# An expert pass's outputs: one VectorE instruction in place of ScalarE's copy and GpSimd's addition

## The edit

ScalarE's `outputs_copy` goes, and so does GpSimd's addition. VectorE gets `outputs`, one instruction that reads the bank, multiplies by the probability, adds the residual rows and writes `y_out`. It stands between the fourth and the fifth `low_part` of a pass, and once behind the last pass. GpSimd keeps the small multiplication ahead of its DMA; it counts a semaphore of its own now. The load of the next b2 waits for the residual rows (`x_rows_ready`) where it waited for GpSimd's addition.

```diff
             def next_b2(e):
-                sp.wait_ge(y_added, last[e] + 1)
+                sp.wait_ge(x_rows_ready, last[e] + 1)
...
-            def outputs_copy(w):
-
-                act.wait_ge(parts_used, PARTS * w + PARTS)
-                act.wait_ge(rows_sent, 16 * w + 16)
-                act.wait_ge(sorted_sent, 16 * NB)
-                act.wait_ge(x_rows_ready, w + 1)
-                act.activation(y_out, bank[:, Y_BANK, :], ACT.Identity, scale=x_rows_w[:, D:D + 1]).then_inc(y_copied, 1)
...
                         for n in range(1, 4):
                             split_high(e, w, n)
-                        outputs_copy(w)
                         for n in range(4, 6):
                             split_high(e, w, n)
...
-            outputs_copy(bounds[NE])
...
+            def outputs(w):
+
+                dve.wait_ge(sorted_sent, 16 * NB)
+                dve.wait_ge(rows_sent, 16 * w + 16)
+                dve.wait_ge(parts_used, PARTS * w + PARTS)
+                dve.wait_ge(x_rows_ready, w + 1)
+                dve.scalar_tensor_tensor(out=y_out, in0=bank[:, Y_BANK, :], scalar=x_rows_w[:, D:D + 1],
+                                         in1=x_rows_w[:, 0:D], op0=ALU.mult, op1=ALU.add).then_inc(y_copied, 1)
...
-                        for n in (1, 2, 3, 4, 5, 7):
+                        for n in range(1, 4):
+                            low_part(e, w, n)
+                        outputs(w)
+                        for n in (4, 5, 7):
                             low_part(e, w, n)
...
+            outputs(bounds[NE])
...
-                        pool.wait_ge(x_rows_ready, w + 2)
+                        pool.wait_ge(pool_step, w + 1)
                         pool.wait_ge(y_copied, w + 2)
-                        pool.tensor_tensor(y_out, y_out, x_rows_w[:, 0:D], ALU.add).then_inc(y_added, 1)
-                        pool.wait_ge(y_added, w + 2)
-                        pool.tensor_tensor(rstd, m_half, m_half, ALU.mult)
+                        pool.tensor_tensor(rstd, m_half, m_half, ALU.mult).then_inc(pool_step, 1)
```

More of the change, by code:

```diff
@@ L329, in perceiver_layer @@
         h_lo_ready = [sem(f"h{p}_lo_ready") for p in range(2)]
-        y_copied, y_added, rows_sent = sem("y_copied"), sem("y_added"), sem("rows_sent")
+        y_copied, pool_step, rows_sent = sem("y_copied"), sem("pool_step"), sem("rows_sent")
         sorted_sent, prob_ready = sem("sorted_sent"), sem("prob_ready")
@@ L1134, in _ @@
             dve.tensor_copy(token, table("token")).then_inc(rows_ready, 1)
-            one_ahead = [*h_copied, *t_filled, *h_relu, *h_lo_ready, y_added, x_rows_ready]
+            one_ahead = [*h_copied, *t_filled, *h_relu, *h_lo_ready, pool_step, x_rows_ready]
             for i, s in enumerate(one_ahead + PARTS * [parts_used]):
```

## The computation

```
n = layernorm(x)                                  # 512 tokens, 512 features
probs = softmax(n @ w_gate + b_gate)              # 8 experts
route_p, e = max(probs), argmax(probs)            # one expert per token
h = relu(n @ W1[e] + b1[e])                       # 2048 hidden features
x = x + (h @ W2[e] + b2[e]) * route_p
```

## Where the time went without the edit

| what | before |
|---|---|
| time, median of 3 runs | 419.38 us (419.14 to 419.81) |
| profiled execution: its time, its span | 419.4 us, 417.7 us |
| PE (TensorE matmuls) busy | 386.1 us, 92% of the span |
| DVE (VectorE) busy | 325.6 us, 78% |
| ACT (ScalarE) busy | 261.9 us, 63% |
| POOL (GpSimd) busy | 61.0 us, 15% |
| chain that ended last | PE 87%, ACT 5%, DVE 2%, DMA 2%, issue 2%, POOL 1% |

### Its profile

One profiled execution on the slowest core, in us unless ns is written; L12 is line 12 of the kernel. 1 busy time (PEld: TensorE's weight loads), 2 busy tenths in 40 slices (PEclk: granted clock), 3 DMA queues, 4 the chain that ended last, 5 costly groups with the idle time before them and its releaser, 6 DMA issues.

```text
span 417.7 us, 5728 instructions
## 1 busy us (share of the span) xinstructions
PE 386.1 (92%) x1642; PEld 275.0 (66%) x1642; DVE 325.6 (78%) x512; ACT 261.9 (63%) x397; POOL 61.0 (15%) x63
## 2 busy tenths in 40 slices
PE   0999999999999897889999999999999999999992
PEld 0756575767984355567677676777767677676770
DVE  2778568999572886668888798898989989898880
ACT  4869588875131022258687696877878686796840
POOL 2130000000000010300040300404022040310402
PEclk9999699999999999969999999999999999999998
DMA  7999555398509900130048999989999999940100
GB/s 213 408 361 359 235 201 202 102 384 316 196 15 387 388 26 6 56 98 25 0 154 296 377 395 392 338 277 383 346 383 392 323 389 350 372 159 1 40 0 1
DMA packets 34415, 97.61 MB, mean 234 GB/s; under 512 B 2954, under 2 KB 3594, under 8 KB 32851
## 3 DMA queue, kind: packets, MB, share of 16 engines
q1 hardware_dynamic: 30322, 90.57, 58.6%
q0 software_dynamic: 2432, 6.60, 5.2%
q10 hardware_dynamic: 1632, 0.11, 0.3%
HBM read 94.08 MB, written 3.68 MB: 234 GB/s over the span
## 4 chain that ended last, share of the span: by engine, by line
PE 87%; ACT 5%; DVE 2%; DMA 2%; issue 2%; POOL 1%; SPq 0%; ACTq 0%; POOLq 0%; DVEq 0%
PE bank L1532 51%; PE bank L1356 7%; PE bank L1337 5%; PE bank L1548 4%; PE bank L1366 3%; DMA ring<-in_wq_t 2%; PE bank L1290 2%; PE bank L1345 2%; PE bank L1402 2%; ACT ring L527 1%; PE bank L1409 1%; ACT ring L520 1%; PE bank L1380 1%; PE bank L1284 1%; PE bank L1317 1%
## 5 line engine op out<-in xcount | busy, mean ns | idle before, releaser
L1176 DVE TENSOR_TENSOR w_lo<-ring,w_hi 128x1024 fp32r<-128x1024 f32 x117 | 144.7, 1263 | 27.4 <-ACT w_hi L703 26.4
L703 ACT ACTIVATE w_hi<-ring 128x1024 fp32r<-128x1024 f32 x117 | 122.0, 1053 | 47.9 <-PE bank L1532 46.9
L1532 PE MATMUL bank<-w_hi,x_hi 128*128 128x512 f32 x144 | 50.5, 433 | 3.7 <-ACT w_hi L703 3.7
L1532 PE MATMUL bank<-ring,work 128*128 128x512 f32 x108 | 49.3, 592 | 0.0
L1532 PE MATMUL bank<-w_hi,x_lo 128*128 128x512 f32 x144 | 46.4, 403 | 0.7 <-issue 0.7
L1532 PE MATMUL bank<-w_lo,x_hi 128*128 128x512 f32 x144 | 46.2, 402 | 0.0
L1532 PEld LDWEIGHTS bank<-w_hi,x_hi 128*128 128x128 f32 x144 | 27.1, 194 | 13.0 <-ACT w_hi L703 6.0
L1264 POOL TENSOR_TENSOR small<-small,x_ext 128x512 f32<-128x512 f32 x9 | 14.8, 1641 | 130.7 <-ACT small L711 130.7
L1532 PE MATMUL bank<-w_hi,h_hi 128*128 128x512 f32 x90 | 33.3, 451 | 0.0
L1532 PEld LDWEIGHTS bank<-w_hi,x_lo 128*128 128x128 f32 x144 | 27.7, 193 | 7.8 <-issue 1.2
L1532 PEld LDWEIGHTS bank<-w_lo,x_hi 128*128 128x128 f32 x144 | 27.6, 192 | 6.7
(11 more groups left out here) (193 smaller groups left out, 599.1 us busy)
## 6 DMA issues: line engine op xcount, KB each, us to landing
ring<-in_w SPq DMA_DIRECT2D x32, 2048.0 KB, 10.7
ring<-in_ctx_turned SPq DMA_DIRECT2D x4, 2048.0 KB, 12.9
ring<-in_ctx SPq DMA_DIRECT2D x4, 2048.0 KB, 15.1
x_ext<-sorted_rows POOLq DMA_DIRECT2D x9, 257.0 KB, 3.0
work<-in_b SPq DMA_DIRECT2D x8, 256.0 KB, 7.8
ring<-in_wq_t SPq DMA_DIRECT2D x1, 1024.0 KB, 9.5
x_ext<-in_x SPq DMA_DIRECT2D x1, 1024.0 KB, 11.9
x_ext<-in_bv POOLq DMA_DIRECT2D x4, 256.0 KB, 16.3
```

What stands on the lines that cost most here:

```text
L703: act.activation(w_hi[:, n % NSPLIT, :, :], weight_part(e, n), ACT.Identity).then_inc(hi_ready, 1)
L1176: dve.tensor_tensor(w_lo[:, n % NSPLIT, :, :], weight_part(e, n), w_hi[:, n % NSPLIT, :, :], ALU.subtract).then_inc(lo_ready, 1)
L1532: ins = pe.matmul(dst, kept, moved, start=start and g == 0 and q == 0, stop=stop and g == 1 and q == len(terms) - 1)
```

## Measured

The edit hardly moved the run time (-0.21%).

The changed kernel took 418.47 us, the median of 22 runs (417.41 to 419.72), and the kernel before 419.52 us in as many runs beside it (418.58 to 420.50). The ratio is 0.9979, with a 95% interval of 0.9971 to 0.9987: of 419.52 us that is 0.9 us (0.5 to 1.2 us). The profiled execution took 418.28 us.

A forecast was written before the change was run, and what follows sets the result against it. The prediction took TensorE to set the pace in the passes, so only the path behind the last matmul counted: 419.38 - 1.25, about 418.1 us, expected between 417.2 and 419.1 us.

The forecast's parts named there:

- Nothing in the passes: Expert passes: TensorE's matmuls stand back to back, so eight of the nine uses of the new instruction should change nothing.
- The price of the new instruction: VectorE's one instruction for the outputs: 0.74 to 0.80 us, against 0.74 us for the bias addition of the same form.
- how the passes take it up: Fifth low part begins about 362.6, not 362.11, over 2 us before TensorE needs it; a gap before the sixth absorbs it.
- The strongest way to the other side: VectorE delays TensorE 0.5 us in each of eight passes: 4 us against 1.25 saved, about 422.1 us; slower had chance 0.07.
- The sum: Behind the last matmul: 1.26 + 0.08 - 0.05 to 0.11, about 1.25 us less, giving about 418.1 us.
- nothing changes from there on: End of the run: the small multiplication and the indirect DMA behind it stay as they are.
- the likely case: Whole kernel: faster by over 0.2%, chance 0.78, against 0.15 for within 0.2% and 0.07 for slower.

## Review

### Why the prediction was right, and where steps of it missed

**The main cause.** The kernel is about 0.9 us faster because the end of the run is shorter, behind the last matmul, where nothing else is left to do. There ScalarE's copy (0.69 us) and GpSimd's addition (1.26 us), one behind the other, gave way to one VectorE instruction of 0.75 us, and the last DMA is issued 5.39 us behind the start of the last matmuls instead of 6.65 us. Of these 1.26 us 0.37 us come back behind the DMA's issue. With the change made only behind the last pass the kernel took 418.89 us against 419.91 us, ratio 0.9980 (0.9962 to 0.9997), about as much as the whole change with 0.9979; with the change made only in the passes it took 420.07 us, ratio 1.0001 (0.9987 to 1.0015). Eight of the nine uses in a run are worth nothing that can be measured.

**Nothing in the passes.** The prediction said that TensorE sets the pace there and that VectorE's additional work would not reach it. That held. The passes stayed 25.1 us long (the third 26.1 us before and 26.3 us after), and TensorE's busy time in eight passes, 201.2 us, did not change, while GpSimd was relieved of 13.5 us and ScalarE of 3.9 us.

**The price of the new instruction.** The prediction took it as 0.74 to 0.80 us, from the instruction that adds the bias, which reads SBUF alone. It takes 744 ns in the median, 751 ns at most, though one operand is in PSUM.

**A step that missed: how the passes take it up.** The prediction had the fifth low part of a pass begin 0.5 us later and end later, and a gap ahead of the sixth take up the delay. There was no such gap, and the reading of the kernel before left something out: its fifth low part was itself slow, 1.95 us instead of 1.22 us, because GpSimd's addition ran beside it (in that pass from 361.29 to 362.97 us). With the addition gone fifth and sixth take 2.35 us together, not 3.08 us. Counted from the start of the fourth low part, the fifth begins 1.80 us behind it instead of 1.52 us, and the sixth ends 4.15 us behind it instead of 4.60 us: earlier, not later, although VectorE has an instruction more. The mean low part fell from 1263 to 1220 ns. So the forecast that the passes are not delayed came true, but not by the gap that it named. That this freed time is worth nothing either is seen in the kernel with the change in the passes alone, which has the quick low parts and the old time.

**The strongest way to the other side.** It was that VectorE's delay would add up over the passes and give 422.1 us. There was no delay to add up: VectorE's idle time ahead of the low part that follows the sixth grew from 0.93 to 1.38 us. With three further such instructions per pass, 1.98 us, the room was used up, TensorE waited 5.8 us in eight passes for VectorE's copy of a block of hidden features where it had waited 1.8 us, and the kernel took 423.34 us, about 3.9 us more than the changed one. The mechanism exists; one instruction is below its reach.

**The sum, and a step that missed in it.** The prediction had 1.25 us less at the end, 418.1 us in all. Up to the DMA's issue the profiles have 1.26 us less. That it agrees so closely is in part luck: VectorE begins 0.19 us behind the last matmul where ScalarE began 0.12 us behind it, and from VectorE to the small multiplication it is 0.09 us where it was 0.14 us from ScalarE to the addition; the prediction had carried both over, and the two misses nearly cancel. The step that failed is that nothing changes from there on. The small multiplication and the DMA did stay as they were, 0.19 and 1.01 us, but from the DMA's issue to the end of the span it was 5.03 us and is 5.40 us, so that 1.26 - 0.37 = 0.89 us are left of the gain. The measured gain is 0.9 us by the ratio (0.5 to 1.2 us), some 70% of the forecast. A gain of over 0.2% was forecast as the likely case; the ratio of 0.9979 is just beyond that, and its interval reaches to both sides of it.

The 0.37 us are no scatter as far as six profiles tell, one execution of each kernel. The stretch took 5.02 us with the change at the end alone and with the change in the passes alone, in both of which GpSimd still has an addition for some window; it took 5.40 us in the changed kernel with three more such instructions in every pass, and again with the three only behind the last pass. In all six GpSimd's closing DRAIN, an instruction behind the DMA, ends 4.77 to 4.79 us behind the DMA's issue; GpSimd's next instruction starts 0.05 us later in the three kernels with 5.02 or 5.03 us and 0.43 us later in the three with 5.40 us. Why it does stays open: the edits differ in the length of GpSimd's program, but no run takes that apart. The times cannot confirm it either: by these profiles the change at the end alone should gain 0.4 us more than the whole change, and the intervals are 0.7 and 1.5 us wide.

### What to carry to other kernels

Where one engine is busy from pass to pass, as TensorE is here, an instruction saved on the others is worth what it saves behind the last pass, once, and not times the number of passes: take the timeline behind the last matmul, and sum it there, up to the end of the span and not only to the last instruction that was edited; here 0.37 of 1.26 us came back behind it. Before work is put on an engine with idle time, find the place where the busy engine next waits for it, and how long that engine idles ahead of it; here 0.74 us fitted and four times as much did not. To tell which of several uses of a change gives the gain, make it at the end alone and in the loop alone.

### What the runs showed of the hardware

GpSimd and VectorE held each other up when both worked from SBUF. GpSimd's addition began while the fourth low part of a pass was running, and took 1.68 us there and 1.26 us at the end with VectorE idle; the fifth low part began while the addition was running, and took 1.95 instead of 1.22 us. Seven low parts of a run are that slow (1.94 to 1.95 us) in both kernels that leave the passes' additions on GpSimd, and none in the four that do not. In the changed kernel GpSimd's multiplication of 4 elements per partition began at 362.31 us, 0.17 us behind the start of a low part, and ended at 363.41 us, just behind that part's end (362.14 + 1.22 = 363.36 us): 1.10 us for what takes 0.19 us at the end of the run. With three more instructions per pass it took 3.37 us in two of the passes, once from 213.62 to 216.99 us, and the three low parts that stand there without a gap ended at 216.94 us. The Trainium skill's page "SBUF — State Buffer" (Who interferes with whom) says that a VectorE instruction with two inputs in SBUF contends with a GpSimd instruction that reads SBUF, and of the pair of ports that they share that "it's an exclusive lock"; the traces agree, with 1.10 against 0.19 us.

The addition cost GpSimd 1.26 us alone, and VectorE's instruction, which multiplies as well, 0.74 us. The Trainium skill's "GPSIMD Engine Reference" (Engine selection) puts elementwise work with two inputs on VectorE, GpSimd being about two times slower; between these two instructions, which are not the same operation, it was 1.7 times.
